# Waiting for the previous unit's gathers after two, not five, gathers of the next

**Profile.** One profiled execution on the slowest core, in us unless ns is written; L12 is line 12 of the kernel. 1 busy time (PEld: TensorE's weight loads), 2 busy tenths in 40 slices (PEclk: granted clock), 3 DMA queues, 4 the chain that ended last, 5 costly groups with the idle time before them and its releaser, 6 DMA issues. The chain is left out here.

```text
span 13854.9 us, 109997 instructions
## 1 busy us (share of the span) xinstructions
PE 8459.1 (61%) x32544; PEld 4121.3 (30%) x32544; DVE 9752.7 (70%) x9864; ACT 4858.1 (35%) x13537; POOL 9276.9 (67%) x9221
## 2 busy tenths in 40 slices
PE   5783657356665558456665568456665567466667
PEld 3241324132332324232332324232232324222223
DVE  6745986569775987669775987669775887644443
ACT  3232543145331543145331553145321553122221
POOL 0005777777777777777777777777777777777771
PEclk7896778667887679767887679767887679788888
DMA  1002121421133111421233111421233111432221
GB/s 72 9 22 66 54 62 53 117 81 53 60 86 110 53 52 60 115 82 53 60 86 110 52 52 59 111 84 54 60 86 110 52 53 60 109 129 81 96 83 49
DMA packets 905628, 1001.99 MB, mean 72 GB/s; under 512 B 697681, under 2 KB 707921, under 8 KB 893074
## 3 DMA queue, kind: packets, MB, share of 16 engines
q0 software_dynamic: 294912, 604.57, 15.3%
q1 hardware_dynamic: 610066, 389.88, 9.2%
HBM read 814.38 MB, written 179.39 MB: 72 GB/s over the span
## 5 line engine op out<-in xcount | busy, mean ns | idle before, releaser
L133 POOL DMA_INDIRECT gat<-corner_tables,idx x9216 | 9276.4, 1007 | 4277.2 <-issue 2772.3
L170 DVE TENSOR_REDUCE dcn<-gat 128x32 f32<-128x1152 f32 x1024 | 2162.2, 2111 | 287.8 <-ACT gat L150 254.3
L150 ACT ACTIVATE gat<-gat,wts 128x32 f32<-128x32 f32 x8752 | 1905.4, 306 | 639.0 <-DMA gat<-corner_tables,idx 638.3
L797 PE MATMUL PS<-hc,ident 128*128 128x512 f32 (+2 forms) x4096 | 1965.3, 640 | 242.4 <-DVE hc L841 199.8
L164 DVE TENSOR_TENSOR gat<-gat,wts 128x1152 f32<-128x1152 f32 (+3 forms) x1024 | 1094.8, 1069 | 942.0 <-DMA gat<-corner_tables,idx 827.8
L864 DVE TENSOR_TENSOR_SCAN hs<-dA,PS 128x1024 f32<-128x1024 f32 x672 | 1531.3, 2279 | 45.5 <-ACT dA L814 18.1
L797 PEld LDWEIGHTS PS<-hc,ident 128*128 128x128 f32 x4096 | 1017.2, 281 | 866.1 <-issue 475.5
L1152 ACT ACTIVATE E<-PS,nmax 128x1024 f32<-128x1024 f32 x512 | 570.5, 1114 | 876.1 <-DVE nmax L1209 737.1
L1073 PE MATMUL PS<-ident,E 128*128 128x128 f32 x4096 | 591.6, 291 | 357.3 <-ACT ET L1142 203.6
L841 DVE TENSOR_TENSOR hc<-hs,PS 128x1024 f32<-128x1024 f32 x672 | 801.6, 1193 | 0.8 <-PE PS L776 0.8
L1742 PE MATMUL PS<-late_M,wp 128*32 128x512 f32 x4480 | 612.8, 696 | 255.9 <-DVE wp L1783 173.2
(11 more groups left out here) (251 smaller groups left out, 10996.0 us busy)
## 6 DMA issues: line engine op xcount, KB each, us to landing
gat<-corner_tables,idx POOLq DMA_INDIRECT x9216
corner_tables<-xp SPq DMA_DIRECT2D x1024, 64.0 KB, 2.2
D<-in_dist_dram SPq DMA_DIRECT2D x8, 4096.0 KB, 14.4
keep_scratch<-X SPq DMA_DIRECT2D x15, 2048.0 KB, 12.7
weighted<-M SPq DMA_DIRECT2D x56, 512.0 KB, 2.7
late_M<-weighted SPq DMA_DIRECT2D x7, 4096.0 KB, 14.2
wqkv<-in_qkv_w_dram SPq DMA_DIRECT2D x8, 3072.0 KB, 11.7
X<-keep_scratch SPq DMA_DIRECT2D x12, 2048.0 KB, 21.2
```

The source lines that it names most:

```text
L133: nc.gpsimd.indirect_dma_start(bd.gat[n % self.NG][:, k * 4 * CG:(k + 1) * 4 * CG], None, bd.rows, bass.IndirectOffsetOnAxis(ap=bd.idx[:, ...
L150: ins = nc.scalar.activation(block, block, ACT.Copy, scale=weights[:, i:i + 1])
L170: nc.vector.tensor_reduce(bd.dcn[m % 2][:, g * CG:(g + 1) * CG], gat[:].rearrange("p (k c) -> p c k", c=CG), AX.X, ALU.add).then_inc(self. ...
L797: mm = nc.tensor.matmul(PS[:, p.ybank(d, h), 0:p.hl], self.ident[:], src[:, j, h * p.hl:(h + 1) * p.hl], start=(c == 0 and j == 0), stop=( ...
```

**Starting point.**

| | before |
|---|---|
| time, median of 3 | 13852.11 us (13852.05 to 13856.55) |
| the profiled execution: its own time / its span | 13856.55 / 13854.9 us |
| busy: GpSimd | 9276.9 us (67%) |
| busy: VectorE | 9752.7 us (70%) |
| busy: TensorE matmul | 8459.1 us (61%) |
| busy: ScalarE | 4858.1 us (35%) |
| VectorE waits for gathers (L164) | 827.8 us, 159 times |
| ScalarE waits for gathers (L150) | 638.3 us, 92 times |
| DMA, queue of the gathers | 604.57 MB, 15.3% of 16 engines' span |
| DMA, hardware queues (all direct loads and stores) | 389.88 MB, 9.2% of 16 engines' span |

**Computes.**

```python
def bilin(img, bx, by, m):
    x0 = jnp.floor(bx)
    y0 = jnp.floor(by)
    wx = (bx - x0)[..., None]
    wy = (by - y0)[..., None]
    ...
    samp = (v00 * (1 - wx) + v01 * wx) * (1 - wy) + (v10 * (1 - wx) + v11 * wx) * wy
    return jnp.einsum('hwpc,hwp->hwc', samp, m)
...
# --- layer 0 (conv_preact): state-space scans ---
x = x + _L0_conv_ref(_gn(x), ...)
# --- layer 1: attention, 8 heads over 1024 pixels ---
x = x + _L1_conv_ref(_gn(x), ...)
# --- layer 2: deformable convolution ---
x = x + _L2_conv_ref(_gn(x), ...)
# --- layer 3: distance matrix, 20 power iterations ---
x = x + _L3_conv_ref(_gn(x))
```

**Change tried.** GpSimd waits for the nine gathers of unit `n - 1` before gather `k == 2` of unit `n`, where it waited before gather `k == 5`. At most 11 gathers can then be in flight, where 14 could. Nothing else differs.

```diff
@@ -123,7 +123,7 @@
         seen = 0
         for i, (n, k) in enumerate(rows):
             m, g = n // G, n % G
-            if k == 5 and n:
+            if k == 2 and n:
                 pool.wait_ge(self.gathered[(n - 1) % self.NG], 16 * KP * ((n - 1) // self.NG + 1))
             if k == 0 and n >= self.NG:
                 pool.wait_ge(self.summed, n - self.NG + 1)
```

**Predicted.** GpSimd was taken to bound most of the kernel; added waits of 75 and 80 us made 155 us, of which its other idle time took back about a fifth, leaving 120 us: 13970 us, between 13865 and 14090 us.

**Outcome.** Slower: a run takes 0.52% more time than it did.

| | before | after |
|---|---|---|
| median | 13854.33 us | 13928.67 us |
| range, 4 runs each | 13852.05 to 13863.52 us | 13926.29 to 13938.86 us |
| ratio, 95% interval | | 1.0052 (1.0038 to 1.0066) |

The kernel became 74 us slower, 0.52% by the ratio. Three further runs of the changed kernel took 13918.57, 13919.74 and 13936.33 us.

What follows compares the result with a forecast made beforehand.

Steps and rivals of the forecast that it cites:

- GpSimd bounds the kernel, so what it loses reaches the end: GpSimd's 9216 gathers take about 12045 us of a 12404 us stretch, so time it loses is mostly paid at the end.
- In quiet stretches nothing changes, since a landing takes 1.6 us and the wait is reached at 2.5 us: Away from loaded stretches, data lands about 1.6 us after the last gather's end, before the new wait at about 2.5 us.
- The loss comes behind bulk loads and stores: Only loaded stretches change; the hardware queues are busy for 9.2% of the span, about 1275 us, or some 108 units.
- The twenty units that already waited would each wait 3.75 us more, 75 us: Twenty units landing too late for the old wait, 63.2 us in total, would each wait up to 3.75 us more, 75 us.
- Another 88 units, beside busy load and store queues, would wait 0.9 us each, 80 us: Of some 108 units beside busy hardware queues, the other 88 would wait about 0.9 us each, 80 us.
- Other idle time of GpSimd would take back a fifth of the loss, leaving 120 us: Idle time behind the reduction, 192.9 us, and later images' index lists, some 74 us, absorbs about a fifth of 155 us.
- The rival, by which fewer gathers in flight relieve the loads and make it faster: Gathers in flight crowd each other; a shorter queue lets them and the loads through sooner, 13810 us; chance of faster 0.06.

**Why the prediction was right, and where its size was off.**

The measured outcome is 74 us more, 13928.67 us after 13854.33, and its main cause is this: GpSimd, which issues gathers almost without pause for 12.4 ms, now reaches the wait for the previous unit's data 2.5 us after that unit's last issue instead of 6.3 us, and behind bulk transfers the data isn't there yet. With the earlier wait only in the 17 of 128 units of an image where that happens, the kernel took 13921.14 us, ratio 1.0050 (1.0033 to 1.0067); with it in all the others, 13857.45 us, ratio 1.0005 (0.9995 to 1.0014).

**GpSimd bounds the kernel, so what it loses reaches the end.** Right. The start of its last gather moved by 68.0 us and the end of the span by 69.8 us in the two profiled executions.

**In quiet stretches nothing changes, since a landing takes 1.6 us and the wait is reached at 2.5 us.** Right. The 110 quiet units with a predecessor waited 4 us in all beyond the ordinary gap, as much as before. With the wait one gather earlier, at 1.25 us, the margin was gone: 926 units waited and the kernel took 14370.86 us, ratio 1.0380. There the curve bends: the move from 6.3 to 2.5 us cost 74 us, that from 2.5 to 1.25 us 442 us, with 170 us more busy time of GpSimd among the causes.

**The loss comes behind bulk loads and stores.** Right, and shown for the heaviest five waits: with the late fetches cut from 6 MB to 1 MB they fell from 41.7 us in all to 5.5 us, and the kernel took 13896.73 us in place of 13928.67 us. For the others (the distance table, the attention weights, an image's input and its weights) only the place in time was seen: in the trace of the changed kernel each wait of over 0.2 us beyond the gap begins within 22 us of such an issue, but for three short ones, 1.0 us in all. That these bytes delay them is likely, but not shown by a run of its own. The Trainium skill, "DMA: Bandwidth & Descriptors", section "Issuing engines are not separate DMA queues", has queues of different engines run on the same 16 DMA engines and interleave; this trace agrees, with the DMA engines 97% busy at 360 GB/s while a gather of 64 KB took 11.1 us to land, and 22% behind it. How the engines choose between the queues, no run here shows.

**The twenty units that already waited would each wait 3.75 us more, 75 us.** Too high. The last image's five at the full fetches went from 4.3 to 5.4 us to 8.1 to 8.7 us, 3 to 4 us each, but another of its units no longer waited at all, since the one before it now took the wait, and the waits behind the distance table moved by -0.7 to +2.9 us and those behind the attention weights by +3.2 to +4.9 us. Over those twenty it was about 51 us.

**Another 88 units, beside busy load and store queues, would wait 0.9 us each, 80 us.** The sum came near by luck, as its parts did not: it was 32 units with 2.4 us each, 77 us. Units beside busy queues were about as many as estimated: in 93 the direct loads and stores took half or more of the DMA engines' time in the 2.5 us before the wait. But only 44 of these waited, all 40 at a share of 70% or more (218 to 406 GB/s) and four of the other 53. Of the 49 that didn't wait, 46 are units 112 to 122 of an image, beside the stores of the next table, at 77 to 106 GB/s.

**Other idle time of GpSimd would take back a fifth of the loss, leaving 120 us.** The fifth was about right, but what it was taken from was too high, and a term was missing. The landing waits beyond the ordinary gap rose by 128 us, from 63 to 191, where 155 were forecast; that is the mis-sized term. Given back were 18.4 us of waits for a unit's sum and 10.5 us of waits for ScalarE, 29 of 128 us: a GpSimd that comes later finds its buffer free. That would leave 99 us, but GpSimd's stretch of gathers grew by only 63 us in the profiled executions. Most of the rest is 32.1 us less busy time, for which the prediction had no term. Some 22 us of that are a slightly shorter step: the distance from start to start of undisturbed gathers was 1.2510 us before and 1.2486 us after, over 9216 gathers. It is no clear gift of the change, as the kernel with the same early wait and small fetches had 1.2508 us; what sets it stays open. The excess of the lengthened gathers fell from about 556 to 546 us, and whether the change did that stays open too. In the six inner images 91 us of extra waits lengthened the gather stretches by 31 us; in the last image, which had next to no waits for a sum to give back (1.5 us), 30 us of waits lengthened it by 25 us.

**The rival, by which fewer gathers in flight relieve the loads and make it faster.** It fell. The four-megabyte distance table landed in 14.4 us before and 14.5 us after by the median, and with the early wait in 110 of 128 units the time was that of before. One group of loads did land sooner, twelve of 2 MB each with the kept activations (21.2 us before, 16.3 us after by the median), but the kernel did not gain by it. Gathers are lengthened by something else than gathers in flight, as told below.

**What to carry to other kernels.**

A wait that is reached later than its event costs nothing, and it can move earlier only by the margin between the two, which is to be read for the loaded stretches and not for the quiet ones: here the landing took 1.6 us in quiet and up to 11 us behind a 6 MB fetch. When the engine that bounds the kernel issues small transfers beside bulk ones, put its completion waits as late as the buffers allow, and look for where the bulk loads are issued in the timeline to know which waits will bite. Price such a change by unit and place, since the few units behind a load carried nearly all of the loss, and let idle time that the same engine spends on other waits take part of it back: here 29 of 128 us.

**What the runs showed that was not expected.**

The place of a wait also decides what the next instruction runs beside. With the wait at gather 1, both GpSimd and VectorE were released by the same landing; the gather that started beside VectorE's multiply of two tensors in SBUF took 1.61 us in the unit shown where it takes 0.94, and 325 units had such a lengthened gather in this place, against 55 in the kernel with the wait at gather 5. GpSimd's busy time was 170 us over that of the kernel with the wait at gather 2, with not one instruction more, while the time was 442 us over it. The Trainium skill, "SBUF — State Buffer", section "Who interferes with whom", says that a VectorE instruction with two SBUF inputs contends with a GpSimd instruction that reads SBUF. These rows agree, for a gather, which reads its index list from SBUF: 0.67 us longer beside a multiply of 1.02 us. The kind of VectorE instruction decides in the trace of the kernel before: of 500 gathers that began with 0.3 us or more of this multiply still to run, 451 took over 1.1 us, but none of 984 beside the scan, which reads one tensor from SBUF and one from PSUM, and none of 1211 beside the reduction, which reads one tensor. Two tensors in SBUF are not the only case, as all 19 beside the scaling `XN<-X,gn_sc` of one tensor were lengthened as well.
